# A graph and expert layer in fp32: input weights of the experts loaded in the edge steps, and expert shares spread by DMA one step ahead

## The chip, the cores and the metric
One core of one Trainium2 chip. The metric is the device time of one execution in microseconds, median of several runs.

## The reference
x is 10000 nodes of 512 features, with 10000 edges (src, dst), dst sorted.

```
x = x + gnn(layernorm(x));   x = x + ffn(layernorm(x))
gnn: xn = batchnorm(h);  agg[n] = mean of xn[src] over edges with dst = n
     conv = relu(agg @ W_conv + b_conv);  attention for the first 64 nodes
     batchnorm(conv + attention + h)
ffn: logits = y @ Wg + bg (8 experts), the best 2, softmax over the two -> comb[n, 8]
     h_e = relu(y @ W1[e] + b1[e]) (64 features each)
     out = sum_e comb[n, e] * (h_e @ W2[e] + b2[e])
     out += 0.5 * (relu(y @ Ws1 + bs1) @ Ws2 + bs2)
```

## The kernel before, in words
The kernel has three blocks, one after the other. Every fp32 product is made from a high and a low part of both operands, by three matmuls (two for the shared expert's output).

**scan_and_edges** (0 to some 498 us) reads x in 20 quads of four 128-row tiles for the statistics, then runs 40 edge steps of 256 edges. In a step GpSimd gathers rows of x by src, TensorE adds rows with equal dst (L990) and multiplies by W_conv (L1008), and GpSimd scatters with accumulation into gsum in DRAM (L468), after the previous step's scatters have landed. SP loads the dst rows of step j once step j - 4 has used its slot (`load_dst`, L333).

**combine_nodes** (some 500 to 698 us) goes over 20 groups of 512 nodes; the last two that it works on (nodes 0 to 1023) stay in SBUF for the next block. Per group, SP loads sums from gsum (L1202) and x (L1211) and saves z to zbuf (L1221). VectorE divides by the degree (L1382 to L1395) and combines (L1408); ScalarE makes the layernorm and the squares; TensorE sums columns for the second batchnorm. SP's order is written out: `save(i)`, `load_sums(i + 3)`, `load_x(i + 3)`, and after i = 0 `load_experts()`, after i = 1 `load_vectors()` (L1259 to L1268). The weights are then split into high and low parts, one slice per group from groups 3 and 9 on (`split_high` L1338, `split_low` L1416). GpSimd makes tables at the start, among them two `pick` tables; VectorE adds them to `pick_expert` (L1440 to L1443), a matrix that copies a row of shares to the 64 partitions of each expert.

**experts** (698 us to the end) goes over 20 groups of 512 nodes, the last of 272. `in_fours` (L1552) unrolls `step(i, r)` by four on each engine, and each engine's step is an order written by hand; waits are counts of semaphores. For group i TensorE's order is: gate and shared expert (`hidden(.., SH, ..)`, 12 matmuls), expert chunk 0 (two experts, 12 matmuls of 512 columns, L2009), transposes of the logits to rows (L2077), transposes of y of group i + 1 (L2000), output tiles of group i - 1 (14 matmuls each, L2050), transposes of comb_in (L2085), chunks 1 to 3, and after each chunk a `spread` matmul (L2025) that takes the shares from hid_low and writes them to all partitions in a PSUM bank. ScalarE applies relu (L1753) and makes y_high (L1737), hid_high (L1758) and the layernorm of later groups (L1728). VectorE finds the two best experts and their shares (L1921 to L1952), multiplies relu_out by the shares (`weigh`, L1908), makes y_low (L1858), adds the output to the rows (L1869), and prepares group i + 2 (`add_z` L1815, `add_shift` L1824, statistics L1832). GpSimd scales z of group i + 2 (L1693) and makes hid_low (L1707). SP loads x of group i + 2 and z of group i + 3 and stores group i - 1 (L1663). The x load waits for the store of the rows that it overwrites.

```
nc.tensor.matmul(spread_bank[:, 0:width], pick_expert[:, c, :], hid_low[:, s, SH, 0:width], ...)
nc.vector.tensor_tensor(product[:, c % 2, 0:width], relu_out[:, c, 0:width], spread_bank[:, 0:width], ALU.mult)
```

Of the kernel before, what the change touches and what calls it, by code (L numbers as in the profile page):

```python
# [21 lines left out]
F32 = mybir.dt.float32  # L22
# [8 lines left out]
P = 128  # L31
# [80 lines left out]
def gnn_moe_kernel(nc, t, out):  # L112
    z = Sizes(t)
    gsum = nc.dram_tensor("gsum", [z.ZT * P, z.RW], F32, kind="Internal").ap()
    zbuf = nc.dram_tensor("zbuf", [z.NG * z.GN, z.D], F32, kind="Internal").ap()
    with ExitStack() as ctx:
# [10 lines left out]
        ring = sb("ring", [P, 6 * z.QT * z.D])  # L127
        with ExitStack() as scope:
            scan_and_edges(nc, scope, z, t, bank, ident, node_affine, attn_rows, bn1, bias_rows, ring, gsum)
        ew = ExpertWeights(z, sb)  # L130
        with ExitStack() as scope:
            combine_nodes(nc, scope, z, t, bank, ident, node_affine, attn_rows, bias_rows, bn2_rows, ring, ew, gsum,
                          zbuf)
        with ExitStack() as scope:
            experts(nc, scope, z, t, bank, ident, bn2_rows, ring, ew, zbuf, out)


def scan_and_edges(nc, scope, z, t, bank, ident, node_affine, attn_rows, bn1, bias_rows, ring, gsum):
# [31 lines left out]
    h_square = sb("h_square", [P, QT + 2, D])  # L170
# [78 lines left out]
    bias_done = sem("bias_done")  # L249
# [62 lines left out]
    def _(sp):  # L312
# [70 lines left out]
        zero(4 * QUADS, z.ZT - 4 * QUADS)  # L383
        for j in range(4, STEPS):
# [186 lines left out]
    def _(dve):  # L571
# [259 lines left out]
        for j in range(STEPS):  # L831
# [8 lines left out]
            if j + 2 < STEPS:  # L840
                same_destination(j + 2)
            if j + 2 == STEPS - 5:
# [227 lines left out]
class ExpertWeights:  # L1070
# [7 lines left out]
    def __init__(self, z, sb):  # L1078
# [5 lines left out]
        self.b_hidden = sb("b_hidden", [P, self.CH])  # L1084
        self.expert_no = sb("expert_no", [P, z.GT, z.NE])
        self.pick_expert = sb("pick_expert", [P, z.HC, P], F32R)


def combine_nodes(nc, scope, z, t, bank, ident, node_affine, attn_rows, bias_rows, bn2_rows, ring, ew, gsum, zbuf):
# [3 lines left out]
    def sem(name):  # L1093
# [6 lines left out]
    b_hidden = ew.b_hidden  # L1100
# [4 lines left out]
    w_in, w_out = sb("w_in", [P, DC, CH * P]), sb("w_out", [P, CH + 1, D])  # L1105
# [3 lines left out]
    pick = [sb(f"pick{k}", [COMB, HC, P]) for k in range(2)]  # L1109
    no_weight = sb("no_weight", [P, HC * P])  # L1110

    g2, b2 = sb("g2", [P, DC]), sb("b2", [P, DC])
# [10 lines left out]
    square_sum = sb("square_sum", [P, D])  # L1123
# [11 lines left out]
    v_loaded, clamped, inv_ready, flag_ready, flag_transposed, flagT_ready = map(  # L1135
        sem, ("v_loaded", "clamped", "inv_ready", "flag_ready", "flag_transposed", "flagT_ready"))
# [8 lines left out]
    LOADS = NE + 14  # L1145
# [51 lines left out]
    def _(sp):  # L1197
# [26 lines left out]
        def load_experts():  # L1224
            for e in range(NE):
                sp.dma_start(w_in[:, :, e * F:(e + 1) * F],
                             t["L0_ffn_W1"][e].rearrange("(c p) f -> p c f", p=P)).then_inc(e_loaded, 16)
            sp.dma_start(w_in[:, :, SH * P + HALF:CH * P],
                         t["L0_ffn_Ws1"].rearrange("(c p) f -> p c f", p=P)).then_inc(e_loaded, 16)
# [10 lines left out]

        def load_vectors():
            with nc.allow_non_contiguous_dma("gate's weights, biases and parameters, small"):
                sp.dma_start(w_in[:, :, SH * P:SH * P + NE],
                             t["L0_ffn_Wg"].rearrange("(c p) e -> p c e", p=P)).then_inc(e_loaded, 16)
                sp.dma_start(b_hidden[:, 0:HC],
                             t["L0_ffn_b1"].rearrange("(c e) f -> (e f) c", e=2)).then_inc(e_loaded, 16)
                sp.dma_start(b_hidden[0:NE, SH:CH],
                             t["L0_ffn_bg"].rearrange("(p a) -> p a", a=1)).then_inc(e_loaded, 16)
                sp.dma_start(b_hidden[HALF:P, SH:CH],
                             t["L0_ffn_bs1"].rearrange("(p a) -> p a", a=1)).then_inc(e_loaded, 16)  # L1250
                for v, n in ((g2, "norm2_g"), (b2, "norm2_b")):
                    sp.dma_start(v[:], t["L0_gnn_" + n].rearrange("(c p) -> p c", p=P)).then_inc(v_loaded, 16)
# [6 lines left out]
        for i in range(NG):  # L1259
# [7 lines left out]
            if i == 1:  # L1267
                load_vectors()  # L1268
# [6 lines left out]
    def _(pool):  # L1275
# [12 lines left out]
        nc.gpsimd.memset(pick[0][:], 1.0)  # L1288
        po.then(nc.gpsimd.memset(pick[1][:], 1.0))
        for k in range(2):  # L1290
            po.then(nc.gpsimd.affine_select(out=pick[k][:], in_=pick[k][:], compare_op=ALU.is_ge, fill=0.0,
                                            base=k * NE * F, pattern=[[P, HC], [1, P]], channel_multiplier=-F))
# [270 lines left out]
def experts(nc, scope, z, t, bank, ident, bn2_rows, ring, ew, zbuf, out):  # L1563
# [114 lines left out]
    def _(pool):  # L1678
# [22 lines left out]
        def step(i, r):  # L1701
# [8 lines left out]
            if next_group(z, i, 2):  # L1710
                scale(i + 2, s)
# [415 lines left out]
```

## Time and profile before

| | us |
|---|---|
| median of 3 runs | 1350.46 (1346.73 to 1350.79) |
| the profiled execution | 1343.55 |
| its span, first to last instruction | 1341.6 |
| TensorE busy | 1201.0 |
| VectorE busy | 911.1 |
| ScalarE busy | 648.4 |
| GpSimd busy | 626.3 |
| DMA | 217.24 MB, mean 162 GB/s |

Times in the rows are in us from the start of the span. PE is TensorE's matmuls, DVE is VectorE, ACT is ScalarE, POOL is GpSimd, SPq the issues of SP's DMA queue. L12 is line 12 of the kernel. A DMA's landing time runs from its issue to the last byte's signal. Busy times of matmuls overlap.

### The profile page before, as it was taken

Reading aid. Unit: us, or ns where it says so; the run is one execution under the profiler, and the core shown is the slowest. Engines: PE = TensorE matmul, PEld = TensorE weight load, DVE = VectorE, ACT = ScalarE, POOL = GpSimd, SP = SyncE. Lnnn points to the kernel's source line nnn. Section 1 sums busy time; section 2 is a strip of 40 time slices with the busy share of each in tenths; the row PEclk is TensorE's granted clock in tenths of the full one; section 3 lists DMA queues with packets and bytes.
Section 4 is the critical chain, followed back from the end, with each engine's and each line's share of the span. In section 5 each row is a group of like instructions: output and inputs, shape, how many; then the busy total and the mean of one; then the engine's idle time right before and its main releaser. Section 6 shows DMA issues by size and latency. Waiting matters only on the chain. (4 is left out here: it accounts for less than half of the span.)

```text
span 1341.6 us, 16634 instructions
## 1 busy us (share of the span) xinstructions
PE 1201.0 (90%) x5315; PEld 830.3 (62%) x5315; DVE 911.1 (68%) x2393; ACT 648.4 (48%) x1050; POOL 626.3 (47%) x509
## 2 busy tenths in 40 slices
PE   5978899999999968688854899999999999999998
PEld 1412477777788832122113788888888888888886
DVE  7576777767677627588868777776667777777632
ACT  3464656655566605577633444444444444444431
POOL 5798466767677532133243333343444333434310
PEclk9989999999999988899986999999999999999999
DMA  9999488877787649999823022223233222222111
GB/s 347 372 338 316 153 218 149 154 149 143 144 146 145 100 72 279 345 399 391 282 109 126 32 94 95 95 95 122 103 124 122 94 95 94 94 94 87 69 43 48
DMA packets 116222, 217.24 MB, mean 162 GB/s; under 512 B 14649, under 2 KB 19797, under 8 KB 116144
## 3 DMA queue, kind: packets, MB, share of 16 engines
q1 hardware_dynamic: 98224, 173.72, 37.0%
q0 software_dynamic: 17920, 42.61, 17.6%
q8 instruction: 33, 0.54, 0.2%
q14 instruction: 45, 0.37, 0.1%
HBM read 133.69 MB, written 82.62 MB: 161 GB/s over the span
## 5 line engine op out<-in xcount | busy, mean ns | idle before, releaser
L1707 POOL TENSOR_TENSOR hid_low<-work,hid_high 128x512 fp32r<-128x512 f32 (+1 forms) x80 | 108.0, 1350 | 365.8 <-ACT hid_high L1758 365.8
L468 POOL DMA_INDIRECT gsum<-arena,scatter_at x80 | 128.5, 1607 | 87.4 <-issue 87.4
L2009 PE MATMUL bank<-y_high,w_in_high 128*128 128x512 f32 (+1 forms) x400 | 160.2, 400 | 1.4 <-DVE y_low L1858 1.4
L2050 PE MATMUL bank<-w_out_high,hid_high 128*128 128x512 f32 (+1 forms) x395 | 157.5, 399 | 0.7 <-issue 0.7
L2009 PE MATMUL bank<-y_high,w_in_low 128*128 128x512 f32 (+1 forms) x400 | 156.9, 392 | 0.0
L2009 PE MATMUL bank<-y_low,w_in_high 128*128 128x512 f32 (+1 forms) x400 | 156.7, 392 | 0.0
L1008 PE MATMUL bank<-w_high,sum_high 128*128 128x512 f32 x320 | 125.4, 392 | 1.0 <-DVE w_low L826 1.0
L1008 PE MATMUL bank<-w_low,sum_high 128*128 128x512 f32 x320 | 125.6, 393 | 0.0
L1008 PE MATMUL bank<-w_high,sum_low 128*128 128x512 f32 x320 | 125.5, 392 | 0.0
L2050 PE MATMUL bank<-w_out_low,hid_high 128*128 128x512 f32 (+1 forms) x316 | 124.9, 395 | 0.0
L2050 PE MATMUL bank<-w_out_high,hid_low 128*128 128x512 f32 (+1 forms) x316 | 124.9, 395 | 0.0
L1303 POOL TENSOR_TENSOR square_sum<-square_sum,z_square 128x512 f32<-128x512 f32 x39 | 52.5, 1346 | 131.2 <-ACT z_square L1335 131.2
L1693 POOL TENSOR_TENSOR ring<-ring,bn_rows 128x512 f32<-128x512 f32 (+1 forms) x79 | 109.3, 1416 | 0.1
L1912 DVE TENSOR_TENSOR work<-work,bank 128x512 f32<-128x512 f32 (+1 forms) x80 | 53.8, 673 | 77.3 <-ACT work L1753 50.1
L990 PE MATMUL bank<-same,h_high 128*128 128x256 f32 x320 | 83.5, 297 | 23.6 <-DVE h_low L740 23.4
L871 PE MATMUL bank<-ring,node_affine 128*1 128x512 f32 (+1 forms) x158 | 75.9, 625 | 29.9 <-POOL node_affine L417 29.9
L1753 ACT ACTIVATE work<-bank,b_hidden 128x512 f32<-128x512 f32 (+1 forms) x80 | 54.0, 675 | 96.2 <-PE bank L2009 96.0
L1758 ACT ACTIVATE hid_high<-work 128x512 fp32r<-128x512 f32 (+1 forms) x80 | 49.8, 623 | 94.3 <-DVE work L1912 94.3
L492 ACT ACTIVATE h_square<-ring,node_affine 128x512 f32<-128x512 f32 (+1 forms) x79 | 59.6, 807 | 73.7 <-DVE node_affine L602 60.1
L431 POOL DMA_INDIRECT ring<-in_x,src_col x80 | 80.4, 1005 | 23.7 <-issue 20.0
L2009 PEld LDWEIGHTS bank<-y_high,w_in_high 128*128 128x128 f32 x400 | 76.3, 191 | 17.2 <-DVE y_low L1858 1.8
L2009 PEld LDWEIGHTS bank<-y_high,w_in_low 128*128 128x128 f32 x400 | 76.0, 190 | 16.9
(274 smaller groups left out, 2767.5 us busy)
## 6 DMA issues: line engine op xcount, KB each, us to landing
ring<-in_x SPq DMA_DIRECT2D x55, 1024.0 KB, 10.3
gsum<-zeros SPq DMA_DIRECT2D x20, 1056.0 KB, 13.7
sum_in<-gsum SPq DMA_DIRECT2D x19, 1056.0 KB, 8.6
out<-ring SPq DMA_DIRECT2D x19, 1024.0 KB, 4.3
ring<-zbuf SPq DMA_DIRECT2D x17, 1024.0 KB, 7.7
zbuf<-ring SPq DMA_DIRECT2D x15, 1024.0 KB, 6.7
dst_row<-in_dst SPq DMA_DIRECT2D x39, 128.0 KB, 4.3
zbuf<-z_late SPq DMA_DIRECT2D x2, 1024.0 KB, 11.9
```

The costliest lines, as they stand in the source:

```text
L431: nc.gpsimd.indirect_dma_start(edge_x[:, j % RING, b, :], None, x[:, :], bass.IndirectOffsetOnAxis(ap=src_col[:, 2 * j + b:2 * j + b + 1], ...
L468: nc.gpsimd.indirect_dma_start(gsum[:, :], bass.IndirectOffsetOnAxis(ap=scatter_at[:, j % 4, b:b + 1], axis=0), rows_out[:, j % 4, b, :], ...
L492: nc.scalar.activation(h_square[0:n, square_slot(J, k), :], node_x[0:n, slot[J], k, :], ACT.Square, bias=node_affine[0:n, a, 1:2], scale=n ...
L871: last = nc.tensor.matmul(x_bank[0:1, :], node_affine[0:n, a, 0:1], node_x[0:n, slot[J], k, :], start=(a == 0), stop=(a == z.FULL), skip_g ...
L990: last = nc.tensor.matmul(bank[2 * s + half][:, c % 2 * EDGES:(c % 2 + 1) * EDGES], part[:, s, a, c * P:(c + 1) * P], same[:, j % 3, a, :] ...
L1008: last = nc.tensor.matmul(bank[4 + 2 * s + b][:], m[:, s, k, at], w[:, k, :], start=(k == 0 and m is sum_high and w is w_high), stop=(k == ...
L1693: nc.gpsimd.tensor_tensor(z_in[0:n, s, tile, :], z_in[0:n, s, tile, :], bn2_rows[0:n, 0, :], ALU.mult).then_inc(scaled, 1)
L1707: nc.gpsimd.tensor_tensor(hid_low[:, s, c, 0:width], product[:, c % 2, 0:width], hid_high[:, s, c, 0:width], ALU.subtract).then_inc(hid_lo ...
L1753: nc.scalar.activation(relu_out[:, c, 0:width], hid_bank[c % 2][:, 0:width], ACT.Relu, bias=b_hidden[:, c:c + 1]).then_inc(relu_ready, 1)
L1912: nc.vector.tensor_tensor(product[:, c % 2, 0:width], relu_out[:, c, 0:width], spread_bank[:, 0:width], ALU.mult).then_inc(product_ready, 1)
L2009: last = nc.tensor.matmul(psum[:, 0:width], w[:, k, c * P:(c + 1) * P], m[:, s, k, 0:width], start=(k == 0 and m is y_high and w is w_in_h ...
L2050: last = nc.tensor.matmul(out_bank[tile % 2][0:n, :], m[:, s, k, at], w[:, k, :], start=(k == SH and m is hid_high), stop=(k == order[-1] ...
```

## The change
1. The loads of W1, Ws1, Wg, the biases and the second batchnorm's parameters move from SP's order in combine_nodes to its order in the edge steps, one expert per step from step 14 on, into `staging` and three small tensors that now live through all blocks. `staging` also takes the places of h_square, square_sum and work. A memset of VectorE in edge step 4 clears the part of `w_in` that is not loaded.
2. pick tables, pick_expert and the spread matmuls are gone. comb_in carries the exact shares too, in columns 32 to 39. After the comb transposes, ScalarE copies them to comb_T, issues a DMA that saves them to `shares` in DRAM, and later two DMAs that load each expert's row to 64 partitions of `share`. weigh multiplies by `share`.
3. Gate, shared expert, logits, the choice of the best two and the shares of group i + 1 are worked out in step i; for group 0 ahead of the first step. The orders of TensorE, ScalarE and VectorE change for it. GpSimd's step has one more wait, for comb_in of its group.

```diff
@@ scan_and_edges, SP
+        FIRST_EARLY, EARLY_LOADS = 14, z.NE + 7
         for j in range(4, STEPS):
             load_dst(j)
+            if j == FIRST_EARLY:
+                sp.wait_ge(w_in_cleared, 1)
+            if j >= FIRST_EARLY:
+                load_early(j - FIRST_EARLY)
...
+        sp.wait_ge(early_loaded, 16 * EARLY_LOADS)
@@ scan_and_edges, VectorE
+            if j == 4:
+                dve.wait_ge(pool_squares, pool_squares_until(QUADS) + 1)
+                dve.wait_ge(pe_squares, pe_squares_until(QUADS) + 1)
+                nc.vector.memset(w_in[:, :, SH * P:CH * P], 0.0).then_inc(w_in_cleared, 1)
@@ combine_nodes, SP
         def load_experts():
-            for e in range(NE):
-                sp.dma_start(w_in[:, :, e * F:(e + 1) * F], ...)
-            sp.dma_start(w_in[:, :, SH * P + HALF:CH * P], ...)
             sp.dma_start(w_out[:, 0:HC, :], ...)
...
             if i == 0:
                 load_experts()
-            if i == 1:
-                load_vectors()
@@ combine_nodes, VectorE
-                nc.vector.tensor_scalar(ew.pick_expert[:].rearrange("p c m -> p (c m)"), no_weight[:], 0.0, None,
-                                        ALU.mult)
                 o.then(nc.vector.tensor_copy(ew.expert_no[:], iota_i[:]))
-                o.then(nc.vector.tensor_tensor(ew.pick_expert[0:COMB], pick[0][:], pick[1][:], ALU.add))
@@ experts, GpSimd, step
+            pool.wait_ge(comb_in_ready, i + 1)
             if next_group(z, i, 2):
                 scale(i + 2, s)
@@ experts, ScalarE, step (new order)
             relu(0)
             if more:
                 high(i + 1, 1 - s, 0)
                 high(i + 1, 1 - s, 1)
+            act.wait_ge(comb_transposed, i + 1)
+            wait_unless_first(act, share_saved, 16 * i)
+            nc.scalar.activation(comb_T[:, 0:width], gate_bank[EXACT:EXACT + NE, 0:width], ACT.Copy
+                                 ).then_inc(comb_ready, 1)
+            nc.scalar.activation(hid_low[0:COMB, s, SH, 0:width], gate_bank[0:COMB, 0:width], ACT.Copy)
+            act.wait_ge(comb_ready, i + 1)
+            nc.scalar.dma_start(shares[s, :, 0:width], comb_T[:, 0:width]).then_inc(share_saved, 16)
             if more:
                 layernorm(i + 1, (r + 1) % 4, (2, 3))
+                high(i + 1, 1 - s, 2)
+            wait_unless_first(act, product_ready, HC * i)
+            act.wait_ge(share_saved, 16 * i + 16)
+            for e in range(2):
+                nc.scalar.dma_start(share[e * HALF:(e + 1) * HALF, :, 0:width],
+                                    shares[s].rearrange("(c e) n -> e c n", e=2)[e, :, 0:width]
+                                    .partition_broadcast(HALF)).then_inc(share_loaded, 16)
             if more:
                 high(i + 1, 1 - s, 3)
             relu(1)
             hidden_high(0)
+            hidden_high(1)
             if more:
+                gate_and_shared(i + 1, 1 - s)
             relu(2)
+            if more:
+                ratios(i + 1)
             hidden_high(2)
+            if more:
+                shared_parts(i + 1, 1 - s)
             if next_group(z, i, 2):
                 layernorm(i + 2, (r + 2) % 4, (0, 1))
             relu(3)
             hidden_high(3)
@@ experts, VectorE, step (new order)
             lows(0, 1)
             output(i - 1, (r - 1) % 4, 0)
             lows(2, 3)
             output(i - 1, (r - 1) % 4, 1)
...
             weigh(0)
             if two_more:
                 add_shift(i + 2, later, 0)
                 add_shift(i + 2, later, 1)
             weigh(1)
...
             output(i - 1, (r - 1) % 4, 2)
...
+            if more:
+                best_two(i + 1, so)
             if two_more:
                 shift(i + 2)
             weigh(2)
+            if more:
+                shares_of(i + 1, so)
             output(i - 1, (r - 1) % 4, 3)
+            if more:
+                shared_rest(i + 1, 1 - s)
             weigh(3)
@@ experts, TensorE, step (new order)
-            pe.wait_ge(y_low_ready, count_of(i, len(tiles)))
-            hidden(i, s, SH, gate_bank, gate_done)
             expert_chunk(i, s, 0)
             transposes(0, 1)
...
             pe.wait_ge(comb_in_ready, i + 1)
             for tile, n in enumerate(tiles):
                 last = nc.tensor.transpose(gate_bank[:, tile * P:tile * P + n], comb_in[0:n, tile, :],
                                            ident[0:n, 0:n])
             last.then_inc(comb_transposed, 1)
+            output(i - 1, 1 - s, 0)
+            transposes(2, 3)
+            output(i - 1, 1 - s, 1)
             expert_chunk(i, s, 1)
-            spread(i, s, 0)
             output(i - 1, 1 - s, 2)
+            if more:
+                gate_and_shared(i + 1, 1 - s)
             expert_chunk(i, s, 2)
-            spread(i, s, 1)
+            if more:
+                logits_to_rows(i + 1)
             output(i - 1, 1 - s, 3)
-            spread(i, s, 2)
             expert_chunk(i, s, 3)
-            spread(i, s, 3)
```

## Rows read from the trace of the kernel before

**Rows 1.** The page, its first part: busy us (share of the span) xinstructions
```profile
PE 1201.0 (90%) x5315; PEld 830.3 (62%) x5315; DVE 911.1 (68%) x2393; ACT 648.4 (48%) x1050; POOL 626.3 (47%) x509
```

**Rows 2.** Chain of waits, one steady step of the expert stage: start, us, what
```profile
1090.90 5.58 PE bank L2009 x24
...
1097.84 6.53 PE bank L2050 x28
...
1121.47 5.58 PE bank L2009 x24
```

**Rows 3.** Timeline of TensorE around a spread matmul: start, us, engine, line, instruction
```profile
1107.64 0.39 PE L2009 MATMUL bank<-y_high,w_in_low 128*128 128x512 f32 x1
1107.87 0.39 PE L2025 MATMUL bank<-hid_low,pick_expert 128*128 128x512 f32 x1
1108.10 0.39 PE L2050 MATMUL bank<-w_out_high,hid_high 128*128 128x512 f32 x1
```

**Rows 4.** Timeline of VectorE, combine stage [idle before <- releaser]
```profile
523.86 1.17 DVE L1408 SCALAR_TENSOR_TENSOR ring<-sum_in,h 128x512 f32<-128x512 f32 x1 [0.53 <-ACT h L1317]
...
544.90 0.17 DVE L1382 TENSOR_SCALAR inv_deg<-sum_in 128x4 f32<-128x4 f32 x1 [9.27 <-DMA sum_in<-gsum]
```

**Rows 5.** Timeline of SP's DMA issues, combine stage
```profile
519.18 10.83 SPq L1226 DMA_DIRECT2D w_in<-in_L_ffn_W  x8
...
535.03 0.59 SPq L1221 DMA_DIRECT2D zbuf<-ring  x1
...
537.46 1.45 SPq L1243 DMA_DIRECT2D w_in<-in_L_ffn_Wg  x1
...
569.57 0.38 SPq L1221 DMA_DIRECT2D zbuf<-ring  x1
...
578.07 0.38 SPq L1221 DMA_DIRECT2D zbuf<-ring  x1
```

**Rows 6.** DMA issues: out<-in, queue, count, KB each, median us to landing
```profile
ring<-in_x SPq DMA_DIRECT2D x55, 1024.0 KB, 10.3
...
sum_in<-gsum SPq DMA_DIRECT2D x19, 1056.0 KB, 8.6
out<-ring SPq DMA_DIRECT2D x19, 1024.0 KB, 4.3
ring<-zbuf SPq DMA_DIRECT2D x17, 1024.0 KB, 7.7
...
dst_row<-in_dst SPq DMA_DIRECT2D x39, 128.0 KB, 4.3
...
g<-in_L_gnn_norm_g SPq DMA_DIRECT2D x2, 2.0 KB, 3.9
```

**Rows 7.** Waits, combine stage: waited for, us in total, times, longest
```profile
DVE inv_deg L1382 <- DMA sum_in<-gsum: 13.0, 4, 9.3
```

**Rows 8.** Windows: us; busy of PE, PEld, DVE, ACT, POOL; clock, DMA share, GB/s
```profile
180.00:200.00 20.00, 17.04 (x84) 14.26 (x83) 11.47 (x36) 9.97 (x17) 11.21 (x9) 0.91 0.97 263
400.00:420.00 20.00, 19.14 (x106) 16.42 (x105) 14.60 (x42) 11.75 (x20) 14.75 (x12) 1.00 0.80 145
600.00:610.00 10.00, 8.96 (x27) 2.44 (x24) 7.70 (x13) 7.75 (x14) 3.41 (x3) 1.00 1.05 403
```

**Rows 9.** Timeline of ScalarE: first y_high copies and two layernorm tiles
```profile
1097.44 1.09 ACT L1737 ACTIVATE y_high<-bank 128x512 fp32r<-128x512 f32 x2 [0.24 <-PE bank L2000]
...
1098.75 1.51 ACT L1728 ACTIVATE y<-ring,ln_shift,ln_rstd 128x512 f32<-128x512 f32 x2
```

**Rows 10.** Timeline of VectorE and GpSimd in the same step, after weigh 0
```profile
1109.66 2.40 DVE L1824 TENSOR_TENSOR ring<-ring,bn_rows 128x512 f32<-128x512 f32 x2
...
1109.89 1.63 POOL L1707 TENSOR_TENSOR hid_low<-work,hid_high 128x512 fp32r<-128x512 f32 x1 [10.02 <-ACT hid_high L1758]
```

**Rows 11.** Timeline of VectorE, first group: the last write of comb_in
```profile
737.42 0.18 DVE L1952 TENSOR_TENSOR comb_in<-comb,comb_high 128x32 f32<-128x32 f32 x1
```

**Rows 12.** Chain of waits: gate and first chunk of group 1
```profile
754.67 5.58 PE bank L2009 x24
```

More of the change, by code:

```diff
@@ L1239, in load_experts @@
                 sp.dma_start(w_out[k * HALF:(k + 1) * HALF, CH, :], t["L0_ffn_Ws2"]).then_inc(e_loaded, 16)
[L1241 to L1252, printed above, removed]
         for i in range(AHEAD):
@@ L1287, in _ @@
                                 base=-3 * NE, pattern=[[0, 1]], channel_multiplier=1).then_inc(tables, 1)
[L1288 to L1292, printed above, removed]
-            last = nc.gpsimd.affine_select(out=pick[k][:], in_=pick[k][:], compare_op=ALU.is_ge, fill=0.0,
-                                           base=F - 1 - k * NE * F, pattern=[[-P, HC], [-1, P]],
-                                           channel_multiplier=F)
-        last.then_inc(tables, 1)
         nc.gpsimd.memset(square_sum[:], 0.0).then_inc(pool_summed, 1)
@@ L1560, in in_fours, with experts @@
         step(i, i % 4)
-def experts(nc, scope, z, t, bank, ident, bn2_rows, ring, ew, zbuf, out):
+def experts(nc, scope, z, t, bank, ident, bn2_rows, ring, staging, ew, zbuf, shares, out):
     def sb(name, shape, dt=F32):
@@ L1891, in _, with best_two @@
             low(0, 0, tile)
-        normalise(1, 1, o)
-        BASE = o.n
-        TOP, FINISH = 10, 2
-        def step(i, r):
-            s = r % 2
-            width = sum(group_tiles(z, i))
-            nt = len(group_tiles(z, i))
-            last_group = isinstance(i, int) and i == NG - 1
-            so = Order(dve, dve_order3, BASE + (TOP + FINISH) * i - (FINISH if last_group else 0))
-            more = next_group(z, i, 1)
-            two_more = next_group(z, i, 2)
-            later = (r + 2) % 4
-            def weigh(c):
-                dve.wait_ge(relu_ready, HC * i + c + 1)
-                dve.wait_ge(weights_spread, HC * i + c + 1)
-                wait_unless_first(dve, hid_low_ready, HC * i + c - 1)
-                nc.vector.tensor_tensor(product[:, c % 2, 0:width], relu_out[:, c, 0:width],
-                                        spread_bank[:, 0:width], ALU.mult).then_inc(product_ready, 1)
-            def lows(*tiles):
-                if more:
-                    for tile in tiles:
-                        low(i + 1, 1 - s, tile)
-            dve.wait_ge(shared_high, i + 1)
-            nc.vector.tensor_tensor(hid_high[0:HALF, s, SH, 0:width], shared_relu[HALF:P, 0:width],
-                                    hid_high[HALF:P, s, SH, 0:width], ALU.subtract).then_inc(shared_low, 1)
+        def best_two(i, so):
+            nt = len(group_tiles(z, i))
             in_register(dve, i + 1)
@@ L1953, in step, with weigh, lows @@
                                     ALU.subtract).then_inc(comb_in_ready, 1)
-            assert so.n == TOP, so.n
-            lows(0)
+        normalise(1, 1, o)
+        shared_rest(0, 0)
+        best_two(0, o)
+        shares_of(0, o)
+        BASE = o.n
+        TOP, FINISH = 10, 2
+        def step(i, r):
+            s = r % 2
+            width = sum(group_tiles(z, i))
+            nt = len(group_tiles(z, i))
+            last_group = isinstance(i, int) and i == NG - 1
+            so = Order(dve, dve_order3, BASE + (TOP + FINISH) * i)
+            more = next_group(z, i, 1)
+            two_more = next_group(z, i, 2)
+            later = (r + 2) % 4
+            def weigh(c):
+                dve.wait_ge(relu_ready, HC * i + c + 1)
+                dve.wait_ge(share_loaded, 32 * i + 32)
+                wait_unless_first(dve, hid_low_ready, HC * i + c - 1)
+                nc.vector.tensor_tensor(product[:, c % 2, 0:width], relu_out[:, c, 0:width],
+                                        share[:, c, 0:width], ALU.mult).then_inc(product_ready, 1)
+            def lows(*tiles):
+                if more:
+                    for tile in tiles:
+                        low(i + 1, 1 - s, tile)
+            lows(0, 1)
             output(i - 1, (r - 1) % 4, 0)
-            lows(1)
+            lows(2, 3)
             output(i - 1, (r - 1) % 4, 1)
@@ L1966, in step @@
                 add_shift(i + 2, later, 1)
-            output(i - 1, (r - 1) % 4, 2)
-            lows(3)
+            weigh(1)
             if two_more:
@@ L1972, in step @@
                 last = statistics(i + 2, later, 1) or last
-            weigh(1)
+            output(i - 1, (r - 1) % 4, 2)
             if two_more:
@@ L2017, in expert_chunk @@
             hidden(i, s, c, hid_bank[c % 2], hidden_done)
-        def spread(i, s, c):
-            width = sum(group_tiles(z, i))
-            if c == 0:
-                pe.wait_ge(comb_ready, i + 1)
-            wait_unless_first(pe, product_ready, HC * i + c)
-            nc.tensor.matmul(spread_bank[:, 0:width], pick_expert[:, c, :], hid_low[:, s, SH, 0:width],
-                             start=True, stop=True).then_inc(weights_spread, 1)
         def output(i, s, tile):
```

185 lines of the change are left out of this document (113 added, 72 removed).

## The prediction
> **What bounds the kernel now.** I read the busy shares first. TensorE is busy 90% of the span and no other engine passes 68% [rows 1]; matmul times overlap, so that share says only where to look. The chain of waits settles it from 755 us to the end: it holds almost nothing but TensorE, in a pattern that repeats with each group of nodes. The same piece starts at 1090.90 and at 1121.47, so a steady step takes 30.57 us, and TensorE has no gap in it [rows 2]. Work taken off TensorE there shortens the kernel; work moved between other engines costs nothing until something that TensorE waits for is late. The price of a matmul is not its listed time: a spread is listed at 0.39 us, but it starts 0.23 us after its predecessor and its successor 0.23 us after it [rows 3].
>
> The combine stage (500 to 690 us) is another case. VectorE leads it, but stands still 9.27 us before 544.90 for the sums of group 4 [rows 4]. The SP queue says why: the nine input-weight loads start at 519.18 and the vector loads at 537.46, so the save of group 1, ready when VectorE ended that group at 523.86 + 1.17 = 525.03, is issued at 535.03, and the sum load of group 4 stands behind it [rows 4, 5].
>
> **Part 1, the loads moved.** SP issues nine W1 and Ws1 loads and six vector loads earlier, past its dst loads of the edge stage, with a wait for one VectorE memset. In the combine stage, save 1 and sum load 4 then go out at about 525.1 and 525.5, since the nine w_out loads that stay take 535.03 - 519.18 - 10.83 - 0.5 (the Ws1 load) = 4.5 us and end at 523.7. At the stage's median landing of 8.6 us [rows 6] the sums land at 534.1; VectorE ends group 2 at 533.1 and, after the first tile of group 3, needs them at 535.6. The stall goes. Before, save 5 leaves at 569.57; groups 3, 4 and 5 at the 8.50 us that the following saves stand apart (578.07 less 569.57) put it at 533.1 + 25.5 = 558.6 [rows 5]. That is -11.0. The ends: if DMA bandwidth sets the stage (the row at 600 to 610 shows a DMA share of 1.05 at 403 GB/s [rows 8]), only the moved 1.2 MB is saved, 3.0 us; all four waits of VectorE for sums are 13.0 [rows 7]. I take 11, as a group's 3.18 MB (one sum load, one x load, one save) in 8.5 us asks for 374 GB/s, under the 403 shown.
>
> The pick tables go too: 4.1 us on GpSimd at the start, beside an idle engine, and two memsets on VectorE, which then waits for the first sums anyway: 0. Late in the stage VectorE loses the 1.25 us of building pick_expert; a weight split of 0.6 us there lengthens a group by 0.33, so I take half to all: -0.7.
>
> In the edge stage SP is idle and runs three steps ahead, so its issues (up to 2.4 us each) are hidden; if its lead went, same_destination would be late. The memset costs VectorE 0.54 us once; up to all of it reaches TensorE. The eleven steps from step 14, some 8 us each, carry 16 GB/s more on queues that are 0.80 busy, beside scatters that each next step waits for [rows 8]. Low end 0. High end: from 180 to 200 us, with the DMA share at 0.97, TensorE was busy 17.04 of 20 us, against 19.14 later [rows 8]; 88 us of that cost 9.2. The load is far nearer to 0.80: I take +1.5. No engine waits for these loads after the edge stage, as they land 15 steps before its end.
>
> **Part 2, spreads removed.** Four matmuls per group leave TensorE. In a steady step 4 x 0.232 = 0.93 us. For groups 1 to 18 that is 16.7; group 19 has 272 columns, 4 x 0.232 x 272/512 = 0.5. Together -17.2. Gate, logits and comb transposes are moved, not removed. ScalarE gains one copy (0.5 us) and three DMA issues (0.38 us each by SP's uncrowded row [rows 5]); it is 48% busy [rows 1]. VectorE's count is unchanged.
>
> **Part 3, the new order, checked for stalls.** I lay out a step of 29.64 us with TensorE never idle, zero at the first expert chunk (12 matmuls, 2.8 us). Then: transposes 0 and 1 to 3.7, comb transposes to 4.2, output 0 to 7.5, transposes 2 and 3 to 8.3, output 1 to 11.6, chunk 1 to 14.4, output 2 to 17.7, gate of the next group to 20.5, chunk 2 to 23.3, logits to 23.6, output 3 to 27.0, chunk 3. Three waits are close.
>
> (a) ScalarE: two y_high copies end near 4.6 (they start 0.69 after the transposes; 1.09 us for two), two comb copies to 5.6, save issued to 6.0, then two layernorm tiles, 1.51 us [rows 9], to 7.6. Transpose 3 wants its tile at 7.9. Slack 0.3. An issue that costs 1 us instead of 0.4 would stall each step 0.3.
>
> (b) The shares: the save lands 3.9 us after issue if it behaves as the small vector loads did among busy queues [rows 6], at 9.6; the loads are issued at 9.6 and 10.0. SP's x and z loads, issued at about 4.0 (VectorE adds output 3 at 29.1, behind the shares; the store lands 4.3 us later [rows 6], and the next x load waits for it), still hold some 0.7 MB; with the 1.05 MB of shares at 385 GB/s, and 1.6 us of latency (4.3 less 1.05 MB at that rate), the shares are in at about S = 16.1. Queued behind weigh 0 are two add_shifts, weigh 1, the product copies on ScalarE, and behind those the next group's logits and shared values, which TensorE wants at 23.3. With one block of VectorE by GpSimd, as in the present step, where the pair of add_shifts takes 2.40 us instead of 1.2 while hidden_low runs [rows 10], this tail is 5.9 us. So the limit is S = 17.4. Slack 1.3 us.
>
> weigh now reads two SBUF tensors, where it read one and a PSUM bank. The pair of add_shifts shows what such an instruction pays beside GpSimd: one wait of about 1.2 us [rows 10]. The Trainium skill ("SBUF — State Buffer", Who interferes with whom) says that VectorE instructions with two SBUF inputs contend with GpSimd ones that read SBUF, and the later blocks fully; by that rule, the trace agrees.
>
> (c) hidden_low 3 ends at about 3.8 of the next step; output 0 needs it after 11 matmuls, at 6.7. Slack 2.9; this output has lost the gate's 2.8 us of cover.
>
> So the steady step loses nothing: 0. The first group fills less: its shares are ready at 737.6 as before [rows 11]; the save goes out at about 740 and lands in 3 to 4 us, the loads take 4.3 to 7.7 [rows 6] and the tail 5.9, and TensorE has no output to do meanwhile. So the logits of group 1 come at 753.2 to 757.6, chunk 3 follows (0.3 + 2.8), and chunk 0 of group 1 starts at 756.3 to 760.7, against 754.67 + 2.8 = 757.5 now [rows 12]: -1.2 to +3.2, and I take +1.
>
> **Sum.** -11.0 - 0.7 + 1.5 - 17.2 + 1.0 = -26.4 us. The profiled execution took 1343.55 us, so its counterpart would be 1317.2. The median of the runs, 1350.46, lies 6.9 above it (lowest 1346.73); the same difference gives 1324.0, my number.
>
> **Rivals.** *A: the shares are late (slower).* Place: TensorE's logits transposes. S depends on two rows that I had to borrow. If a broadcast load is slower than the 128-partition ones, S passes 17.4 and every further us is a us per step. At the 7.7 us of the z load from the second issue [rows 6] S = 17.7: stall 0.3. At the 10.3 us of the x loads, the slowest here [rows 6], S = 20.3: stall 2.9 per step, 18 steps = +52, net +26, that is 1376. It decides once 18 stalls pass 26.4 us, 1.5 us each, at S = 18.9. For it: all 16 queues read the same 16 KB, which no row shows at this size, and the transfer is two half-width ones. Against: the dst broadcasts land in 4.3 us among busy queues [rows 6], and the queues are empty for most of a step.
>
> *B: half-rate shares.* Each share load reaches 64 partitions. If such a load runs at half the rate, 1.05 MB takes 2.7 us more: S = 18.8, or down to 17.5 if the x and z loads use the other half meanwhile. The stall is 0.1 to 1.4 us per step, 2 to 25 us in all: 1326 to 1349, middle 1337. The Trainium skill ("SBUF — State Buffer", Door 1 and "Can I just issue two DMAs to hit both halves?") says just this: 64 partitions reach half the ports, and two such transfers serialize. No row here shows a large half-width load.
>
> *C: the stage of the combine is held by bandwidth.* Then part 1 gives 3 instead of 11: 1332. For: the DMA share of 1.05. Against: demand below the rate shown.
>
> *D: ineffective change:* if TensorE's step were set by something else than its own instructions, the spreads would leave holes and only part 1 counts: 1341. The chain without gaps speaks against it.
>
> **Chances.** Forecast (within 6 us of 1324) 0.50; B's stalls in part 0.20; A beyond its decisive point 0.11; C 0.11; D and heavier contention in the edge stage 0.08. A measurement of this kernel can tell 0.3%, 4 us, from no change. Faster by more: forecast, C, most of B and of D: 0.83. Within: 0.06. Slower: A, 0.11. The range: low end with the terms at -13, -1.2, 0, -18 and 0, and 3 us of run spread: 1315. High end B's upper middle: 1343.
>
> **What would show it.** No spread line on TensorE; steps 29.6 us apart in the chain; no VectorE wait on sum_in above 2 us and save 5 near 559; edge stage ended within 2 us of before; the first chunk of group 1 some 9 us earlier than now. I am wrong if TensorE's transposes of logits or y wait in each step, if VectorE's weigh waits for DMA and TensorE behind it, or if the gap before the sums of group 4 stays.

## The result, and the profile after

The changed kernel takes 1371.4 us (median of 4 runs, 1369.9 to 1372.4), the kernel before 1349.35 on the same chip: 1.0178 times as long (95% interval 1.0158 to 1.0198), 22 us slower where 26 us faster was forecast. The profiled executions have spans of 1370.5 and 1341.6, which is 28.9 apart; the account below is made between these two.

First the page, its first part and the share loads in its list of DMA issues (KB each, median us to landing), beside [rows 1]. TensorE has 80 matmuls fewer, yet its busy share fell from 90% to 88%: it waits.

```profile
PE 1207.6 (88%) x5235; PEld 825.6 (60%) x5235; DVE 906.2 (66%) x2390; ACT 659.5 (48%) x1070; POOL 613.4 (45%) x503
...
share<-shares ACTq DMA_DIRECT2D x38, 512.0 KB, 9.4
```

The chain of waits (start, us, what) says for what. Where [rows 2] had TensorE alone, this step, whose chunk 0 starts at 1017.67, has the share load in the middle of it:

```profile
1025.76 0.58 ACTq L1812
...
1026.37 10.45 DMA share<-shares
...
1037.54 1.29 DVE ring L1858 x2
1038.83 1.71 DVE staging L1993
...
1041.19 0.57 ACT of_expert L1750
...
1042.61 0.38 PE bank L2074 x4
1042.99 3.45 PE bank L2105 x14
```

From the landing at 1036.82 the chain runs through weigh 0, two add_shifts, weigh 1 beside GpSimd (1.7 us), the product copy, the logits copy and the relu of the shared expert to TensorE's logits transposes (L2074) at 1042.61. That is the queue the forecast had laid out, with a tail of 5.8 us where it had 5.9. The waits (us in total, times, longest) name both ends of it:

```profile
DVE staging L1993 <- DMA share<-shares: 64.4, 15, 6.5
PE bank L2074 <- ACT shared_relu L1754: 33.8, 17, 4.4
```

In the combine stage, VectorE's wait of 9.27 us for the sums of group 4 [rows 4] has become 2.25, and SP sends save 1 in time (532.64 is 25.8 us after the stage's start at 506.80; before, 535.03 was 35.2 after 499.85). Save 5, the last line of SP here, left 61.7 us after the stage's start, for 69.7 before and 58.8 in the forecast. The timeline of SP and of VectorE:

```profile
506.80 1.48 SPq L1240 DMA_DIRECT2D sum_in<-gsum  x3
...
532.64 0.42 SPq L1259 DMA_DIRECT2D zbuf<-ring  x1
...
568.45 0.38 SPq L1259 DMA_DIRECT2D zbuf<-ring  x1
```

```profile
545.48 0.17 DVE L1390 TENSOR_SCALAR inv_deg<-sum_in 128x4 f32<-128x4 f32 x1 [2.25 <-DMA sum_in<-gsum]
```

SP's issues mark the stages in every trace (sum_in, z_late save, first z load, the stores), so the span can be cut there and the pieces subtracted, in us:

| piece | before | after | difference | forecast |
|---|---|---|---|---|
| to the first sum load | 499.85 | 506.80 | +7.0 | +1.5 |
| to the save of z_late | 166.2 | 156.9 | -9.3 | -11.7 |
| to the first z load | 41.6 | 41.6 | 0 | 0 |
| to the first store | 75.1 | 82.3 | +7.2 | +1.0 here in all |
| 16 steps between stores | 489.1 (30.57 each) | 520.5 (32.53 each) | +31.4 | -14.9 |
| to the end | 69.8 | 62.4 | -7.4 | -2.3 |

The last piece is shorter and the first longer in part because a group's gate now runs a step ahead: the first group has it on top, the last step is without it. The store also leaves later in its step, so the two pieces are best read together. The last piece is as short without share loads (62.3 us in e4, below).

### The profile page after: what moved, and what is told of

Read it like the earlier page. It is cut to its first block, busy times and chain, and to the rows that moved or that the text cites. A ratio compares the mean times of both kernels' runs of the same rounds, so it can differ in the third digit from the quotient of the medians.

```text
span 1370.5 us, 16611 instructions
## 1 busy us (share of the span) xinstructions
PE 1207.6 (88%) x5235; PEld 825.6 (60%) x5235; DVE 906.2 (66%) x2390; ACT 659.5 (48%) x1070; POOL 613.4 (45%) x503
## 4 chain that ended last, share of the span: by engine, by line
PE 21%; DMA 11%; DVE 8%; ACT 4%; issue 4%; POOL 1%; ACTq 1%; DVEq 0%; POOLq 0%
PE bank L2105 10%; DMA share<-shares 10%; PE bank L2059 8%; DVE staging L1993 3%; DVE ring L1858 2%; PE bank L2050 2%; DVE ln_stats L1866 1%; DMA shares<-of_expert 1%; ACT y L1734 1%; ACT y_high L1743 1%; ACT shared_relu L1754 1%; ACTq L1812 1%; POOL ring L1698 0%; ACT hid_high L1790 0%; ACT of_expert L1750 0%
## 5 line engine op out<-in xcount | busy, mean ns | idle before, releaser
L1712 POOL TENSOR_TENSOR hid_low<-staging,hid_high 128x512 fp32r<-128x512 f32 (+1 forms) x80 | 106.9, 1337 | 361.8 <-ACT hid_high L1790 361.8
L2105 PE MATMUL bank<-w_out_high,hid_high 128*128 128x512 f32 (+1 forms) x395 | 166.4, 421 | 0.0
L1993 DVE TENSOR_TENSOR staging<-staging,share 128x512 f32<-128x512 f32 (+1 forms) x80 | 73.8, 924 | 86.0 <-DMA share<-shares 64.4
L1790 ACT ACTIVATE hid_high<-staging 128x512 fp32r<-128x512 f32 (+1 forms) x80 | 49.7, 622 | 158.4 <-DVE staging L1993 158.3
L1312 POOL TENSOR_TENSOR staging<-staging,z_square 128x512 f32<-128x512 f32 x39 | 52.2, 1337 | 125.8 <-ACT z_square L1344 125.8
L1785 ACT ACTIVATE staging<-bank,b_hidden 128x512 f32<-128x512 f32 (+1 forms) x80 | 53.8, 673 | 106.2 <-PE bank L2059 105.2
L1698 POOL TENSOR_TENSOR ring<-ring,bn_rows 128x512 f32<-128x512 f32 (+1 forms) x79 | 100.4, 1303 | 4.3 <-DVE comb_in L1967 4.3
L1892 DVE TENSOR_TENSOR y_low<-bank,y_high 128x512 fp32r<-128x512 f32 (+1 forms) x79 | 52.4, 683 | 72.4 <-ACT y_high L1743 68.8
L528 ACT ACTIVATE staging<-ring,node_affine 128x512 f32<-128x512 f32 (+1 forms) x79 | 59.4, 807 | 77.0 <-DVE node_affine L638 63.8
L1909 DVE TENSOR_TENSOR ring<-ring,bank 128x512 f32<-128x512 f32 (+1 forms) x79 | 53.8, 681 | 64.4 <-PE bank L2105 64.3
## 6 DMA issues: line engine op xcount, KB each, us to landing
gsum<-zeros SPq DMA_DIRECT2D x20, 1056.0 KB, 12.7
```

What stands on the lines that cost most here:

```text
L528: nc.scalar.activation(h_square[0:n, square_slot(J, k), :], node_x[0:n, slot[J], k, :], ACT.Square, bias=node_affine[0:n, a, 1:2], scale=n ...
L1698: nc.gpsimd.tensor_tensor(z_in[0:n, s, tile, :], z_in[0:n, s, tile, :], bn2_rows[0:n, 0, :], ALU.mult).then_inc(scaled, 1)
L1712: nc.gpsimd.tensor_tensor(hid_low[:, s, c, 0:width], product[:, c % 2, 0:width], hid_high[:, s, c, 0:width], ALU.subtract).then_inc(hid_lo ...
L1785: nc.scalar.activation(relu_out[:, c, 0:width], hid_bank[c % 2][:, 0:width], ACT.Relu, bias=b_hidden[:, c:c + 1]).then_inc(relu_ready, 1)
L2105: last = nc.tensor.matmul(out_bank[tile % 2][0:n, :], m[:, s, k, at], w[:, k, :], start=(k == SH and m is hid_high), stop=(k == order[-1] ...
```

## The experiments

**Part 1 alone (e1).** The change's diff up to the combine stage, less these parts, and `experts` as before:

```
+        self.pick_expert = sb("pick_expert", [P, z.HC, P], F32R)
+    pick = [sb(f"pick{k}", [COMB, HC, P]) for k in range(2)]
+    work = staging            # in experts
```

> The kernel before with part 1 alone: first weights and vectors loaded in the edge steps, spreads and the order of the expert steps left as they were. My forecast's terms for this part (-11.0 in the combine stage, +1.5 in the edges; the pick tables stay) give 1340 beside a kernel before of 1349.5. The trace of the changed kernel speaks for less: its scan and edge stages ended 7.0 us later and its combine stage was 9.3 us shorter. If both belong to this part, the time is 2 us under the kernel before, 1347; if the 3.3 us that the scan stage was late before any early load is another run's chance, 1344. Expert stage within 1 us of before in all cases.

1345.3 us, ratio 0.9982 (0.9965 to 0.9998): 2.4 us faster. The combine stage began at 506.42 and took 157.3 us (8.8 less), as in the changed kernel. A surprise in the expert stage: its code is that of before, but a step takes 30.71 us and not 30.57, because 24 chunk matmuls take 5.60 to 5.61 us and not 5.58 [rows 2]. So part 1 gives little, and the loss is in part 2 or 3.

**No share loads (e4).**

```
-            for e in range(2):
-                nc.scalar.dma_start(share[e * HALF:...], ...).then_inc(share_loaded, 16)
-            act.wait_ge(share_saved, 16 * i + 16)
+        nc.vector.memset(share[:], 0.25).then_inc(share_loaded, 1)      # once
```

> The changed kernel with the share loads left out of every step (the shares are one constant, set once, so the weighting of the experts is left out); the save of the shares stays, but nothing waits for it. Theory 'the shares' landing is all of the stall': steps of 29.6 to 29.9 us, time 1320 to 1327, as laid out in the forecast. Rival 'the order itself stalls' (ScalarE's late copies, VectorE behind GpSimd, TensorE's clock): steps stay above 31 us and the time above 1345.

1323.25 us, ratio 0.982 (0.9803 to 0.9837), with steps of 29.80 us (store at 780.33, seventeenth at 1257.13). The new order is sound; what is lost hangs on the share loads. Span against span, e4 is 51.1 us under the changed kernel: 43.7 in the 16 steps (2.73 each), 5.6 in the first group.

**Other addresses (e3) and long pieces (e5).**

```
e3: -  shares[s].rearrange("(c e) n -> e c n", e=2)[e, :, 0:width].partition_broadcast(HALF)
    +  x[e * HC * P:(e + 1) * HC * P].rearrange("(c p k) d -> p c (k d)", c=HC, k=2)[:, :, 0:width]
e5: +  share[e * HALF:(e + 1) * HALF].rearrange("p c n -> p (c n)"),
    +  shares[s, e].rearrange("c n -> (c n)").partition_broadcast(HALF)       # shares is [2, e, c, n]
```

> The changed kernel with the two 64-partition share loads reading different addresses of the input x for each partition in place of the same rows for all (so the experts are weighted by other numbers; sizes, pieces of 2 KB, queue and waits are the same). Theory 'width': still some 205 GB/s and a landing of 9 to 10 us, time 1366 to 1376. Theory 'same addresses': the landing falls to 6 to 7 us and the time to 1325 to 1340.

> The changed kernel with the shares kept in DRAM so that each partition of a share load reads one piece of 8 KB in place of four of 2 KB; still two loads of 64 partitions, still the same rows for all. It separates two things of e2, where one load over two groups of 64 partitions took 22 us: the long piece and the outermost dimension of 2. Theory 'outer dimension': here it is 64, so all queues work and nothing of e2's loss shows: 1366 to 1376 (205 GB/s as in the changed kernel). Theory 'long pieces of the same row': 1500 or more.

e3 took 1367.9 us (1.0131 to 1.0193 of before), e5 1369.85 (1.0126 to 1.0194). Neither the common address nor the 2 KB pieces matter: both kernels still load 64 partitions at a time. Once the x and z loads are through, their windows of 1 us show 193 to 229 GB/s (e3) and 182 to 231 (e5), as the changed kernel's do (below). In e5 the median landing fell to 6.9 us, but in most steps of its chain the loads were issued later, behind a save that took 3.6 to 6.1 us to land, and the time is the same.

**128 partitions in one load, twice (e2, e6).** e2 uses e5's layout with both experts in one load, `shares[s].rearrange("e c n -> e (c n)").unsqueeze(1).broadcast_to([2, HALF, HC * GN])`, so its outermost dimension is 2. e6 puts the two experts of a chunk on alternate partitions:

```
+ nc.scalar.dma_start(share[:].rearrange("p c n -> p (c n)"),
+                     shares[s].rearrange("e c n -> e (c n)").partition_broadcast(HALF))    # outermost: 64
+ turned(w_in_high): "p (k e f) -> p k f e" in the weight splits; W2 and b1 loaded as "e f d -> f e d"
```

> The changed kernel with each group's shares brought by one load that writes all 128 partitions (1 MB, 8 KB in a piece) in place of two of 64 partitions (512 KB each, 2 KB pieces). Theory 'width': a half-width load runs at half the rate (the trace has 205 GB/s while shares alone move). Then the shares are in 2.5 to 3.5 us sooner, the wait of TensorE in each step shrinks from 3.4 us to 0 to 1, and the time is 1322 to 1335. Theory 'same addresses': all queues reading the same 16 KB are slow at any width: 1371, no change. Theory 'collision' with the x and z loads: they stand in front in the same rings, so under 1 us of a step comes back: 1355 to 1371.

> The changed kernel with the two experts of a chunk on alternate partitions (the weights and biases are laid out to match), so that one share load writes all 128 partitions with 64 as its outermost dimension, 8 KB pieces. Theory 'width': once the x and z loads are through, 1 MB takes 2.6 us at some 400 GB/s in place of 5.1 at 205. The shares are in 2.6 us sooner, 19 times, and TensorE's wait of 3.4 us falls to about 0.8: 1322 to 1333. Rival 'the queues are slow with these pieces whatever the width' (e3 excludes only the same addresses): 1366 to 1376. Some 1 us may be lost in the combine stage to the more awkward weight splits.

e2 took 1676.8 us: one load takes 22.8 us. Its windows (us; busy of PE, PEld, DVE, ACT, POOL; granted clock, DMA share, GB/s) show 53 GB/s and a DMA share of 0.13, which is 2 of 16 engines. None of my three theories had this: I had fixed the width and broken the spread.

```profile
1030.00:1034.00 4.00, 4.00 (x18) 3.19 (x17) 0.00 (x0) 0.00 (x0) 0.00 (x0) 1.00 0.13 53
```

By the Trainium skill ("DMA: Bandwidth & Descriptors", Rules for kernel authors) an outermost dimension of size c under 16 confines a DMA to at most c engines; the trace agrees, 0.13 being 2/16. e6 took 1329.8 us, ratio 0.9853 (0.9826 to 0.988): the same megabyte, written to 128 partitions in one load, turns 22 us lost into 18 won. The windows at the end of a step's loads, of the changed kernel and then of e6:

```profile
1028.00:1030.00 2.00, 2.00 (x10) 1.60 (x9) 1.23 (x3) 0.00 (x0) 0.00 (x0) 1.00 1.03 389
...
1031.00:1032.00 1.00, 1.00 (x5) 0.78 (x5) 1.00 (x3) 0.00 (x0) 0.00 (x0) 1.00 1.07 203
1032.00:1033.00 1.00, 1.00 (x6) 0.81 (x5) 0.49 (x1) 0.69 (x1) 0.00 (x0) 1.00 1.05 211
1033.00:1034.00 1.00, 1.00 (x6) 0.82 (x5) 0.00 (x0) 0.00 (x0) 0.00 (x0) 1.00 1.08 217
```

```profile
1012.00:1013.00 1.00, 1.00 (x6) 0.82 (x5) 1.00 (x3) 0.00 (x0) 0.00 (x0) 1.00 1.08 449
1013.00:1014.00 1.00, 1.00 (x6) 0.82 (x5) 0.84 (x2) 0.44 (x1) 0.00 (x0) 1.00 0.98 410
```

The first row has the last of the x and z loads in it. Then the half-width shares are alone: all engines are busy (shares of 1.05 to 1.08) and move 203 to 217 GB/s. At the same share e6's load moves 410 to 449. A full DMA share is thus no sign of full speed. Nor is it the number of loads that counts: in e4 x and z, two loads of 128 partitions each with nothing beside them, move 354 to 401 GB/s.

**The x and z loads cut (e7).**

```
-            sp.dma_start(rows[r][:, 0:whole, :], x[bass.ds(i * GN, whole * P), :]...)
+            sp.dma_start(rows[r][:, 0:whole, 0:128], x[bass.ds(i * GN, whole * P), 0:128]...)     # z_in alike
```

> The changed kernel with the x and z loads of the expert stage cut to 128 of 512 columns (the rest of the rows of x and z is left out, so normalisation and output work on other data; same waits and issues). It prices the collision: in the trace the shares have the queues to themselves only from 1030.5 us on, 4.7 us after their issue. Theory 'collision plus half width': the shares start at once and are in about 6.5 us after issue in place of 10.4, time 1320 to 1330. If the half-width load is slow by itself, whatever else moves, they need the same 9 to 10 us: 1360 to 1371.

1325.3 us (0.980 to 0.9852). Alone the half-width shares still ran at 203 to 240 GB/s, but began at once, and the median landing fell from 9.4 to 6.3 us. So two things together made them late: the rate, and what stood in front. With either one taken away the steps are as long as without share loads, or nearly so: 29.79 us in e7, 30.11 in e6, 29.80 in e4.

**The order of issue (e8, e9, e12).**

```
PE:   comb transposes ahead of expert_chunk(i, s, 0), not behind transposes(0, 1)
ACT:  relu(3); comb_save(i + 1); hidden_high(3)     share loads ahead of layernorm(i + 1, .., (2, 3))
DVE:  e8 alone: weigh(0) ahead of the add_z of group i + 2
e9:   e6 with this order, weigh(0) left behind add_z
e12:  e9, but in step 0 comb's transposes behind chunk 0 and the first y transposes
```

> The changed kernel in another order: comb's transposes ahead of chunk 0 (comb_in was ready at 1017.67, as chunk 0 began), ScalarE copies and saves comb before the last hidden_high of the group before, the share loads are issued ahead of the layernorm copies of tiles 2 and 3, and weigh 0 stands ahead of the adds of z on VectorE. Nothing of the transfers is changed. The save goes out some 3.8 us earlier and the share loads at about 4.5 to 5 after chunk 0's start in place of 8.1, ahead of the x and z loads. The shares are then in at 12 to 14.5, under the limit of 17.4, and the step is TensorE's own 29.6 to 29.9: 1320 to 1330. Rival: x and z now come late, VectorE waits in the adds of z with weigh 1 behind them: 1335 to 1360.

> e6 (alternate partitions, one 128-wide share load) with comb's transposes, copies and save in the order of e8, and weigh 0 left behind the adds of z as in the changed kernel. All 3 MB of a step's loads are then issued within 1.5 us at full rate: 3 MB at 400 GB/s is 7.9 us, so shares, x and z are in some 13 to 14 us after chunk 0's start, the adds of z end by 16.5, weigh 0 starts before the 17.4 that I laid out, and TensorE waits no more. Theory 'width and order of issue are all': 1321 to 1327, against 1329.8 for e6 and 1323.3 for e4 without share loads. Rival, as e8 went: x and z lose more than the shares gain, the adds of z end after 17.5 and the time is over e6's, 1330 to 1350.

> e9 with the first group in the order of the changed kernel: chunk 0 and the transposes of group 1 ahead of comb's transposes, and its copies and save behind those of y; from group 1 on comb's transposes stand at the end of the step before, which is where e9 has them. From the first z load to the first store e9 took 84.7 us (702.59 to 787.31), e6 79.5 and e4, without share loads, 76.8. Theory 'TensorE had nothing to do while comb came': the stretch falls to 79.5 to 80.5, its steps stay at 29.8, and the time is 4 to 5 us under e9's 1329.1: 1324 to 1326. Rival 'the length of the chain sets the first group in any order': 84 to 85 and 1328 to 1331.

e8 took 1404.2 us (1.0378 to 1.0459 of before), slower than the changed kernel and 44 us over the upper range that was expected. Its chain and VectorE's timeline:

```profile
1037.86 12.43 DMA share<-shares
```

```profile
1050.39 0.69 DVE L1998 TENSOR_TENSOR staging<-staging,share 128x512 f32<-128x512 f32 x1 [5.63 <-DMA share<-shares]
1051.01 3.59 DVE L1854 TENSOR_TENSOR ring<-ring 128x512 f32<-128x512 f32 x4
...
1055.72 0.68 DVE L1998 TENSOR_TENSOR staging<-staging,share 128x512 f32<-128x512 f32 x1
```

The share loads went out at 1037.23, between x (1037.11) and z (1037.79), and everything landed late and together; from 1042 to 1049 the windows have 227 to 277 GB/s, so the half-width load slows the transfers beside it too (z's median landing is 12.7 us, 9.9 in e9 with the same order and the full width). The shares were in 17.5 us after chunk 0's start, and I had put the adds of z (3.6 us) into the tail behind weigh 0: it took 8.2 us (1050.29 to the logits at 1058.49) for 5.8, and TensorE waited 2.77 us. With a tail of 5.8 that would have been some 0.4. But z landed with the shares, so in the changed kernel's order weigh 0 would have waited for these adds as well. The experiment changed two things, and no run tells them apart.

e9 took 1329.1 us (0.9832 to 0.9911), 2 over its range. TensorE is without a gap from step to step (29.80 us, as e4), but its first group took 84.7 us to the first store, for e6's 79.5, and ate the gain. e12 mends that to 83.3 (701.90 to 785.18), 1.4 us of the 4 to 5 expected, so the rival, the length of the first group's chain, holds for most of it. e12: 1326.9 us, ratio 0.9857 (0.9835 to 0.9879). e6, e9 and e12 can't be told apart by their intervals; each is faster than both kernels of the case.

**Where the loads stand (e10, e11, e13).** e10 is e1 without the weight loads, and with the five small loads in the last edge step; e11 the kernel before once more; e13 is e12 with the W1 loads moved:

```
-  sp: load_early(j - FIRST_EARLY)
+  sp: load_early(z.NE + j - FIRST_EARLY)
+  act, combine stage, first: for e in range(NE): nc.scalar.dma_start(w_in[:, :, e * F:(e + 1) * F], ...)
```

> e1 (the kernel before with part 1 alone) with the nine W1 and Ws1 loads and the gate's left out, and the five small vector loads issued in the last edge step; so the experts' first weights are whatever the buffer held. Memset, shared buffer and waits stay. e1's combine stage begins 6.6 us later than in the kernel before. Theory 'the loads cost the edge steps DMA time': it now begins at 500 to 502, and the time is 1338 to 1342. Rival 'something else in the first two stages' (the 3 us that were lost before any early load): 503 to 506, time 1342 to 1346.

> The kernel before, unchanged, once more: a second profiled execution, as the border of the edge and the combine stage moves between executions (501.8 to 507.4 us in the nine profiled ones with part 1) and the one of the kernel before, 499.85, may be an early one. Theory 'part 1 costs the edge steps 5 to 7 us': again 499 to 501. Rival 'the borders scatter': 502 to 505.

> e12 with the eight W1 loads (1 MB) taken out of the edge steps and issued at the start of the combine stage by ScalarE in its own queue, where no save and no sum load stands behind them; Ws1, the gate's weights and the vectors stay in the edge steps. Theory 'the edge steps pay 4 to 5 us for the 1 MB, and the combine stage was held by SP's queue, not by bandwidth': the combine stage begins at 500 to 501.5 (mean 505.0 in the ten profiled executions with all early loads, 500.2 in the three without), keeps most of its 9 us, and the time is 2 to 5 us under e12. Rival 'the 1 MB costs the combine stage what the edges get back': the stage is 3 us longer and the time within 2 us of e12's.

The first sum load came at 500.11 in e10 and at 500.78 in e11, beside 499.85; in the eleven profiled executions with all early loads it came at 501.8 to 507.4, 504.7 on average. So the first two stages are 4.4 us longer with early loads, not 1.5 (e10: 1342.2 us, 0.9947 to 0.9979 of before). Some of that cannot be their traffic: the first of them goes out at 231.04, and the first scatter of the edge stage, ahead of it, already comes at 167.4 on average in the eleven and at 165.1 in the three, 2.3 us later. That leaves 2.1 us for the rest of the edge stage. And e13, with only the small ones left there, began at 506.00, in the one execution that was profiled. What costs these 4.4 us stays open. e13 took 1336.1 us (0.9891 to 0.9926), 9 over e12; its combine stage was 7.3 us longer than e12's, for a reason neither theory had. ScalarE's timeline:

```profile
506.02 13.55 ACTq L1372 DMA_DIRECT2D staging<-in_L_ffn_W  x8
519.61 0.60 ACT L1341 ACTIVATE flagsT<-bank 128x512 fp32r<-128x512 f32 x1 [33.93 <-issue]
```

Eight issues in a row took 1.7 us each and held ScalarE for 13.55 us; the first save left 24.0 us after the stage's start, for 17.4 in e12. [Rows 5] had the warning: the same eight took SP 10.83 us in a row, 1.35 each, where the changed kernel's SP issues them one per edge step in 0.43 to 0.47 each.

## Why the prediction was wrong

**The step that failed is (b) of part 3, the time at which the shares are in.** It gave S = 16.1 against a limit of 17.4. The limit was right: the logits started at 1042.61 after a wait of 1.56 us, and the shares were in at 1036.82 - 1017.67 = 19.15, so the limit was 17.6. S was not, and three of its terms were off. The loads were issued earlier than assumed, at 8.1 us and not 9.6 (-1.5): the save, issued at 5.3, had landed by then, 2.8 us later at most and not 3.9, and the chain has the issue follow the y_high copy of tile 2. (In three steps of the chain it did wait for the save, which took 3.0 to 5.1 us.) In front of them stood not 0.7 MB of x and z but 1.6: SP issued those at 5.2 and 5.8 us, not 4.0, and the windows from 1026 to 1036 sum to 2.6 MB, of which 1.05 are shares (0.9 MB at 385 GB/s: +2.3). And the shares ran at some 205 GB/s, not 385 (1.05 MB: 5.1 us for 2.7, +2.4). 16.1 - 1.5 + 2.3 + 2.4 = 19.3. The first two belong together: an issue 1.5 us earlier by itself finds 0.6 MB more in front, so the pair comes to +0.8, the price of x and z issued late. The rate, +2.4, is the largest part of the miss, and alone takes S past the limit.

**The rivals.** B's mechanism, the half-rate of 64 partitions, is what e5 and e6 show; I had it priced at 1326 to 1349, as it kept the forecast's 0.7 MB. A's mechanism, TensorE waiting for its logits transposes, and its point of decision, S = 18.9, are what happened; it was given 0.11. Each was held for a case of its own where one caused the other. The Trainium skill ("SBUF — State Buffer", Door 1 and "Can I just issue two DMAs to hit both halves?") puts 64 partitions at 8 of the 16 ports and about 218 GB/s at most, and has two such transfers serialize; the trace agrees, with 203 to 217 GB/s. I put the full rate into the sum because the trace of before had no row against it, which was no reason for it.

**A term that was missing: the clock.** By A's count S = 19.15 costs 18 x 1.75 = 31 us. The stall was 2.73 per step, 43.7 in 16. TensorE's waits for the logits are 33.8 us in 17, about 2.0 each. The rest is what follows some of these waits. Windows and chain of the step before:

```profile
1009.00:1010.00 1.00, 0.35 (x5) 0.36 (x5) 1.00 (x3) 0.97 (x2) 0.57 (x1) 1.00 0.00 0
...
1013.00:1014.00 1.00, 1.00 (x3) 0.74 (x3) 0.96 (x10) 0.21 (x1) 0.52 (x1) 0.50 0.00 0
```

```profile
1010.03 5.01 PE bank L2105 x14
```

TensorE stood still for 2.37 us before the logits, then the granted clock fell to 0.50, the level of 1.2 GHz, and the 14 matmuls of output 3 took 5.01 us, against 3.45 a step later at 1.00, behind a wait of 1.56 us. In seven steps of the chain output 3 took 4.7 to 6.1 us, 11.5 us more in all than at 3.46. So the wait of 2.37 us cost 3.9. The length of the wait alone does not settle it: one of 2.64 us, at 1206.95, was followed by 3.46.

**The other terms.** *Spreads:* forecast 0.93 per step, measured 30.57 - 29.80 = 0.77 (e4). The spreads were sized right: the matmuls that stay take 5.60 to 5.61 us per 24 in every kernel with part 1, not 5.58, and against e1, which has that too, the difference is 30.71 - 29.80 = 0.91. *The order:* (a) ScalarE had room: two share issues cost 1.43 us and made the y_high copy behind them 1.0 late, and TensorE did not wait for it in this step; (c) held as well, as the gapless chain of e9 shows. *Combine stage:* forecast -11.7, measured -9.3. The stall was not gone but 2.25 us long: the nine w_out loads kept SP for 6.0 us and not 4.5, so save 1 left 0.6 late, and the sum load behind it, issued at 533.10, landed after 12.3 us, not at the median of 8.6. That is a part of rival C, which the queues' DMA share of 1.05 had spoken for. *Edge stage:* forecast +1.5, measured +7.0 here and +4.4 on average, of which 2.3 stand ahead of the first early load and 2.1 behind it. *First group:* +1.0 forecast, or -1.3 with the last piece; first and last pieces together gave -0.2 in the changed kernel and -5.9 in e4, whose shares need no load; the loads cost 5.6 there.

## What to carry to other kernels

A transfer that replaces work on the bound engine needs a start, a rate and a list of what is in front of it, and each can undo the gain: here 1 MB at 205 GB/s behind 1.6 MB lost 22 us, and the same megabyte as one 128-partition load won 18. Lay a broadcast to two groups of partitions out so that they alternate, which keeps both the 128 partitions and a long outermost dimension. And where a rule and the silence of the trace stand against each other, put the rule's price into the sum, and count the pair of rivals that share a cause as one.

## What the runs showed of the hardware

- Half-width loads keep all 16 DMA engines busy (share 1.05 to 1.08) at 203 to 217 GB/s, and hold down what runs beside them (227 to 277 GB/s together in e8).
- A load with an outermost dimension of 2 took 22.8 us for 1 MB (53 GB/s).
- The share issues on ScalarE took 0.58 to 1.12 us each (median 0.63) and the save issues 0.27 to 0.55. The eight W1 issues took 1.7 us each in a row on ScalarE (e13), 1.35 in a row on SP (before), and 0.43 to 0.47 one by one on SP (the changed kernel).
- The same expert code runs its matmuls 0.5% slower (5.60 to 5.61 for 5.58 us per 24) in each kernel with part 1, whose buffers lie elsewhere. Why stays open.
